# Cross-attention scores: separate query and key projections, two heads in the row halves of the array

## The chip, the core and the metric

The kernel runs on one core of one Trainium2 chip. The metric is device time in microseconds (us) of one execution. PE is TensorE, DVE is VectorE, ACT is ScalarE, POOL is GpSimd, and SP is the engine whose queue issues most DMAs. TensorE takes a float32 product as two instructions; "float32r" operands take one each.

## The reference, cut to what matters

One decoder layer on 64 sequences of 128 tokens with 128 features: causal self-attention with one head, cross-attention with 16 heads of 64 to a context of 120 rows of 96 features (plus one learned null key and value), and a mixture of eight experts of which each token takes two. After each part x is added and the sum normalized.

```python
x = _layernorm(x + _L0_attn_ref(x, L0_attn_Wq, L0_attn_Wk, L0_attn_Wv), axis=-1)
x = _layernorm(x + _L0_xattn_ref(x, ctx_768, mask_BxS2_bf1, ...), axis=-1)
x = _layernorm(x + _L0_ffn_ref(x, L0_ffn_Wg, L0_ffn_W1, L0_ffn_W2), axis=-1)
# cross-attention, inside _L0_xattn_ref:
x = layer_norm(x, g_norm)
q = x @ Wq                                    # 128 -> 16 heads of 64
k, v = jnp.split(context @ Wkv, 2, axis=-1)   # 96 -> 16 heads of 64 each
k = jnp.concatenate([nk, k], axis=2)          # 121 keys with the null key
v = jnp.concatenate([nv, v], axis=2)
sim = jnp.einsum('bhid,bhjd->bhij', q * sqrt_scale, k * sqrt_scale)
sim = jnp.where(full_mask[:, None, None, :], sim, max_neg)
attn = jax.nn.softmax(sim, axis=-1)
out = jnp.einsum('bhij,bhjd->bhid', attn, v) # then @ Wout and a layer norm
```

## The kernel before, in words

Sequences (called batches in the code, index k) are worked in 16 groups of four (g). The order on every engine is written out by hand, and engines wait for each other through counting semaphores. All engines run `group(g)` for g = 0 to 16 (`all_groups`, L284); groups 2 to 14 are a loop.

**Cross-attention scores.** For each head the kernel multiplies Wq and Wk once, in the setup, into one matrix G of 128 x 98 (L1188 to L1195; the 98 columns are 96 context features, a null column and a mask column). Per group, `project` (L1149) forms A = G^T x1 for all 16 heads, each as three float32r products of 512 columns (`mm3`, L1096): high part by high part, low by high, high by low. ScalarE copies each result out with `keep_A` (L632), which adds 1 in the mask row. The context comes as rows, is turned on TensorE with `turn_ctx` (L1142), and VectorE copies, casts and subtracts it into high and low parts in `keep_ctxT` (L834). `score` (L1206) is then one float32 product per head, 98 rows deep, 128 queries by 121 keys; the mask comes with it through the mask row and column.

**One batch on TensorE** (`group`, L1226): turn the eight probability tiles of the first half of the heads of the batch before (`turn_probs`); `score` the first eight heads of this batch; form its values from the context (L1264); the output product of the batch two before (L1273); weigh the values with the turned probabilities (`weigh`, L1218, whose 64 columns use the two column halves of the array); turn the second half; `score` the second eight heads; weigh again. Between these stand the steps of the next group's self-attention: its x is turned in batch 0 (`self_xT`), projected in batch 0 (`self_AV`), scored in batch 1, turned in batch 1, weighed in batch 2; x1 is turned in batch 3 amid the second scores (`turn_x1`), and all 16 projections of the next group follow in batch 3, in the four banks of two PSUM pairs in turn.

**Softmax.** For each half of the heads VectorE takes the maxima (L885) and subtracts them (L888), ScalarE takes the exponential (`exp_half`), VectorE sums (L895) and takes reciprocals, and GpSimd scales the probabilities (`norm_probs`, L513) before TensorE turns them.

**Routing.** The experts of a group's tokens are chosen in batch 3 (`route_top2`), ranked by the last TensorE products of the group (L1331 to L1339), read by VectorE in batch 0 of the next group (`route_ranks`, L962; `route_slots`, L1001), and scattered by GpSimd with indirect DMAs, four in batch 0 and four in batch 1 (`scatter`, L516). GpSimd also does the variance roots (`rsqrt`).

**DMA.** SP's queue loads context and x of later groups in `group` (L346), each as soon as its buffer is free.

Lines with the names above are printed here.

Of the kernel before, what the change touches and what calls it, by code (L numbers as in the profile page):

```python
# [30 lines left out]
F32 = mybir.dt.float32  # L31
# [12 lines left out]
CA = C + 2  # L44
NULL_ROW, MASK_ROW = C, C + 1
GB = 4
NG = B // GB
HH = H // 2
HB = HH // 2
X, K2, FI = 8, 2, 256  # L50
# [47 lines left out]
def decoder(nc, x, ctx_in, mask, wq_s, wk_s, wv_s, g_norm, null_kv, wq_c, wkv, wout, g_out, wg, w1, w2, out):  # L98
    with ExitStack() as stack:
# [27 lines left out]
        row_bias = sb("row_bias", [CA, 1])  # L127
        wqk = sb("wqk", [D, D])
        wv_self = sb("wv_self", [D, D])
        G_hi, G_lo = sb("G_hi", [D, H, CA], F32R), sb("G_lo", [D, H, CA], F32R)  # L130
        wv_aug = sb("wv_aug", [CA, H * E])
        wv_hi, wv_lo = sb("wv_hi", [CA, H * E], F32R), sb("wv_lo", [CA, H * E], F32R)
# [4 lines left out]
        mask_u8 = sb("mask_u8", [B, S2], U8)  # L137
        mask_f = sb("mask_f", [B, S2])
        maskT = sb("maskT", [S2, B])
# [19 lines left out]

        ctx_rows = sb("ctx_rows", [KEYS, GB, CA])  # L160
        ctxT = sb("ctxT", [CA, GB, KEYS])
        ctxT_hi, ctxT_lo = sb("ctxT_hi", [CA, GB, KEYS], F32R), sb("ctxT_lo", [CA, GB, KEYS], F32R)
        A = sb("A", [128, H, GB, T])
# [32 lines left out]
        for name in """self_in cross_in small_in wout_in ffn_in mask_in ident_set unused_set rows_set token_no zero_set consts setup_T setup_Ts setup_qk setup_G setup_Gs setup_mask setup_done wv_split  # L196
                       x_in ctx_in xs_filled ys_filled x2_saved scattered
                       scores_done v_done PT_done a_done pv_done wout_done
                       xT_done sA_done sV_done sS_done sPT_done sPV_done x1T_done ctxT_done x2T_done logits_done rank_done
                       shifted_done totals_done out_centred out_var r2_done  # L200
                       sS_masked r1_done r1_var x1_done x2_done mask_col picked_done rank_read slots_done dlt_done r2_var
                       probs_done probs_normed v_kept PT_kept a_kept OT_kept
                       xT_kept sA_kept sV_kept sP_done sPT_kept x1T_kept ctxT_kept x2T_kept logits_kept ex_done
                       out_rstd x1_rstd x1_norm x2_rstd x1_saved x1T_split ctxT_split
                       dve_chain pool_chain act_chain waited""".split():
            s[name] = sem(name)


        with ExitStack() as early:
            def eb(name, shape, dt=F32):  # L210
                return early.enter_context(nc.sbuf_tensor(name, shape, dt))

            wq_a, wk_a = eb("wq_a", [D, D]), eb("wk_a", [D, D])
            wqT_a, wkT_a = eb("wqT_a", [D, D]), eb("wkT_a", [D, D])
            wq_sb = eb("wq_sb", [D, H * E])
            wk_aug = eb("wk_aug", [CA, H * E])
            wg_sb = eb("wg_sb", [X, D])
            wqT, wkT = eb("wqT", [128, 8, D]), eb("wkT", [128, 8, CA])
# [6 lines left out]

        flat_A = A[:].rearrange("p h b t -> p (h b t)")
        place_A = [0]

        def in_A(*shape):
            at, size = place_A[0], shape[0] * shape[1]  # L230
            place_A[0] = at + size
            assert place_A[0] <= H * GB * T
            return flat_A[:, at:at + size].rearrange("p (r n) -> p r n", n=shape[1])

        act_u = in_A(2, SG)
        hid = [in_A(2, SG) for _ in range(2)]
        yg = [in_A(4, D) for _ in range(2)]
        xg = [in_A(4, DW) for _ in range(RING)]
# [8 lines left out]
        yb = [flat_A[:, i * 2 * GB * D:(i + 1) * 2 * GB * D].rearrange("p (b j d) -> p b j d", j=2, b=GB) for i in range(TRING)]  # L247
# [27 lines left out]
        CTX_SLOT = 6  # L275

        def slot_of(h):
            return h if h < CTX_SLOT else h + 1

        def bank(slot):  # L280
            pair = ps_w if slot % 4 < 2 else ps_t
            return pair[:CA, slot % 2, :]
# [28 lines left out]
        def _(sp):  # L311
            sp.dma_start(x_raw[:], x[0:GB].rearrange("b t d -> t b d")).then_inc(s["x_in"], 16)
            for dst, src in ((wq_a[:], wq_s), (wk_a[:], wk_s), (wv_self[:], wv_s)):
                sp.dma_start(dst, src).then_inc(s["self_in"], 16)
            sp.dma_start(wg_sb[:], wg).then_inc(s["self_in"], 16)
            for dst, src in ((wq_sb[:], wq_c), (wk_aug[0:C, :], wkv[:, 0:H * E])):
                sp.dma_start(dst, src).then_inc(s["cross_in"], 16)
            sp.dma_start(mask_u8[:], mask).then_inc(s["mask_in"], 16)
            sp.wait_ge(s["zero_set"], 1)

            sp.dma_start(ctx_rows[0:S2, :, 0:C], ctx_in[0:GB].rearrange("b j c -> j b c")).then_inc(s["ctx_in"], 16)

            for dst, kv in ((wk_aug, 0), (wv_aug, 1)):
                sp.dma_start(dst[NULL_ROW:NULL_ROW + 1, :].rearrange("o (h e) -> o h e", h=H),
                             null_kv[kv:kv + 1, :].unsqueeze(1).broadcast_to([1, H, E])).then_inc(s["small_in"], 16)
            sp.dma_start(g_col[:], g_norm.rearrange("(d o) -> d o", o=1)).then_inc(s["small_in"], 16)
            sp.dma_start(g_out_bc[:], g_out.rearrange("(o d) -> o d", o=1).broadcast_to([T, D])).then_inc(s["small_in"], 16)
            sp.dma_start(wv_aug[0:C, :], wkv[:, H * E:2 * H * E]).then_inc(s["small_in"], 16)
# [14 lines left out]
            sp.wait_ge(s["r1_done"], 1)  # L343
            sp.dma_start(x_raw[:], x[GB:2 * GB].rearrange("b t d -> t b d")).then_inc(s["x_in"], 16)

            def group(g):  # L346
                def batches(dram, i):
                    part = dram[i * GB:(i + 1) * GB] if isinstance(i, int) else dram[bass.ds(i * GB, GB)]
                    return part.rearrange("b j c -> j b c")

                if more(g):
                    sp.wait_ge(s["ctxT_done"], g + 1)
                    sp.dma_start(ctx_rows[0:S2, :, 0:C], batches(ctx_in, g + 1)).then_inc(s["ctx_in"], 16)
                if isinstance(g, int) and g == 0:
                    preset_slots()
                if routes(g):
# [90 lines left out]
        def _(pool):  # L447
# [6 lines left out]
            chain.link(pool.memset(wk_aug[C:CA, :], 0.0))  # L454
            chain.link(pool.memset(wv_aug[C:CA, :], 0.0))
            chain.link(pool.memset(ctx_rows[:], 0.0))
            null_mark = ctx_rows[:, :, NULL_ROW:NULL_ROW + 1]
            chain.link(pool.affine_select(out=null_mark, in_=null_mark, pattern=[[0, GB], [0, 1]], compare_op=ALU.not_equal,
                                          fill=1.0, base=-S2, channel_multiplier=1))
            chain.link(pool.memset(zeros[:], 0.0))  # L460
            chain.link(pool.memset(neg_half[:], -0.5))
            chain.link(pool.memset(unused[:], 0.0))
            pool.memset(taken[:], 0.0).then_inc(s["zero_set"], 1)
            for t in (causal, row_bias):
                chain.link(pool.memset(t[:], 0.0))
            for t in (before, ones_b):
                chain.link(pool.memset(t[:], 1.0))

            chain.link(pool.affine_select(out=causal[:], in_=causal[:], pattern=[[-1, T]], compare_op=ALU.is_ge,
                                          fill=MASKED, base=0, channel_multiplier=1))  # L470
# [4 lines left out]
            chain.link(pool.affine_select(out=row_bias[:], in_=row_bias[:], pattern=[[0, 1]], compare_op=ALU.not_equal,  # L475
                                          fill=1.0, base=-MASK_ROW, channel_multiplier=1))
# [20 lines left out]
            def split(hi, lo, whole, done):  # L497
                alone(pool)
                chain.link(pool.tensor_copy(hi, whole))
                alone(pool)  # L500
                pool.tensor_tensor(lo, whole, hi.bitcast(F32), ALU.subtract).then_inc(done, 1)

            self_norm(0)

            pool.wait_ge(s["small_in"], 16 * 5)
            split(wv_hi[:], wv_lo[:], wv_aug[:], s["wv_split"])
# [17 lines left out]
            def group(g):  # L524
                for k in range(GB):
# [77 lines left out]
        def _(act):  # L603
# [3 lines left out]
            def self_xT(g):  # L607
                act.wait_ge(s["xT_done"], g + 1)
                copy(xT[:].rearrange("p b t -> p (b t)"), ps_w[:, F, :]).then_inc(s["xT_kept"], 1)

# [21 lines left out]
            def keep_A(g, heads):  # L632
# [794 lines left out]
```

## Time and profile before

| | |
|---|---|
| three timed executions, us | 1398.14, 1393.51, 1394.04; median 1394.04 |
| profiled execution, span, us | 1398.6 |
| instructions | 28169 |
| busy share of the span | PE 88%, weight loads 76%, DVE 69%, ACT 54%, POOL 50% |
| costliest group on PE | L1207 scores, 2048 instructions, 256.3 us busy |
| costliest on POOL | L513 scaling of the probabilities, 128 times, 231.1 us |
| costliest on DVE | L888, L885 and L895, 128 times each, 149.3, 148.0 and 147.9 us |

The span is that of one execution under the hardware profiler, from its first to its last instruction; its own time isn't listed apart from the three above. Of the span, the attention stage fills about 33 to 1025 us and its last outputs run on a little beyond; the experts follow, and in the last 68 us the results are combined, without TensorE. A row of the timeline merges equal neighbours: it starts where the first of them starts and its length runs to the end of the last, so the distance between the starts of two rows is what the first occupies on a busy TensorE.

### The profile page before, as it was taken

The page shows a single profiled execution, that of the slowest core. Times are in us where ns is not written, and L with a number is a line of the kernel's source. Part 1 is how long each engine was busy: PE and PEld are TensorE (multiplying, and loading weights), DVE is VectorE, ACT ScalarE, POOL GpSimd, SP SyncE. Part 2 cuts the span into 40 slices and gives each one's busy share as a digit, 9 for nine tenths or more (in the row PEclk, how much of TensorE's full clock was granted, in tenths as well). Part 3 has the DMA queues.
Part 4 walks back from the last instruction along what each step waited for, and adds up shares of the span by engine and source line. Part 5 has one row for each costly group of instructions (what it writes and reads, how often), then busy time and mean ns, then how long its engine had stood idle before and what let it go on. Part 6 is the DMA issues. An engine that isn't in the chain of part 4 may idle for free. (4 is left out here: it accounts for less than half of the span.)

```text
span 1398.6 us, 28169 instructions
## 1 busy us (share of the span) xinstructions
PE 1231.4 (88%) x9719; PEld 1065.7 (76%) x9719; DVE 958.5 (69%) x2083; ACT 751.0 (54%) x1143; POOL 702.6 (50%) x800
## 2 busy tenths in 40 slices
PE   5999999999999999999999999999985199999800
PEld 4788888888788888888888888888884188888700
DVE  3576787878787877878787878778774245455456
ACT  2666656565756666565656566665642133333225
POOL 3233363637354453635363644536354357777766
PEclk7999999999999999999999999999988599999955
DMA  3750300000000000000000000000000223333368
GB/s 81 311 210 21 136 24 14 30 5 30 13 23 17 24 15 20 23 13 30 5 30 13 23 15 26 15 20 23 0 24 10 67 61 91 94 94 86 112 204 250
DMA packets 74218, 80.57 MB, mean 58 GB/s; under 512 B 15954, under 2 KB 58467, under 8 KB 74176
## 3 DMA queue, kind: packets, MB, share of 16 engines
q1 hardware_dynamic: 64960, 63.08, 14.4%
q0 software_dynamic: 9216, 16.94, 3.7%
q8 instruction: 25, 0.41, 0.1%
q14 instruction: 17, 0.14, 0.0%
HBM read 35.64 MB, written 46.43 MB: 59 GB/s over the span
## 5 line engine op out<-in xcount | busy, mean ns | idle before, releaser
L513 POOL TENSOR_TENSOR P<-P,rec 128x968 f32<-128x968 f32 x128 | 231.1, 1805 | 317.6 <-DVE rec L897 317.4
L1207 PE MATMUL ps_scores<-ctxT,A 98*128 98x121 f32 x2048 | 256.3, 277 | 6.5 <-DVE shifted L888 5.6
L1207 PEld LDWEIGHTS ps_scores<-ctxT,A 98*128 98x128 f32 x2048 | 241.5, 193 | 12.4 <-DVE shifted L888 9.1
L885 DVE TENSOR_REDUCE top<-ps_scores 128x8 f32<-128x968 f32 x128 | 148.0, 1156 | 105.0 <-PE ps_scores L1207 103.3
L574 POOL DMA_INDIRECT result_rows<-A x160 | 156.9, 981 | 71.3 <-issue 67.3
L519 POOL DMA_INDIRECT routed_rows<-routed,slot x128 | 128.9, 1007 | 120.5 <-DVE slot L938 80.0
L659 ACT ACTIVATE P<-shifted,rn 128x968 f32<-128x968 f32 x128 | 141.0, 1101 | 84.1 <-DVE shifted L888 82.3
L895 DVE TENSOR_REDUCE total<-P 128x8 f32<-128x968 f32 x128 | 147.9, 1156 | 27.0 <-ACT P L659 24.0
L1094 PE MATMUL ps_turned<-ident,P 128*121 128x128 f32 x1024 | 147.4, 288 | 21.6 <-POOL P L513 21.3
L1094 PEld LDWEIGHTS ps_turned<-ident,P 128*121 128x121 f32 x1024 | 122.6, 186 | 42.4 <-POOL P L513 24.9
L888 DVE TENSOR_TENSOR shifted<-ps_scores,top 128x968 f32<-128x968 f32 x128 | 149.3, 1166 | 5.5
L605 ACT ACTIVATE PT<-ps_turned 121x1024 f32<-121x1024 f32 x128 | 130.7, 1021 | 39.0 <-PE ps_turned L1094 39.0
L1221 PE MATMUL ps_values<-PT,V 121*64 121x128 f32 x2048 | 144.3, 281 | 1.3 <-ACT PT L605 1.1
L1273 PEld LDWEIGHTS ps_work<-wout_sb,OT 128*128 128x128 f32 x1024 | 125.2, 193 | 6.6 <-ACT OT L605 0.9
L1221 PEld LDWEIGHTS ps_values<-PT,V 121*64 121x64 f32 x2048 | 109.6, 137 | 24.7 <-issue 12.9
L1273 PE MATMUL ps_work<-wout_sb,OT 128*128 128x128 f32 x1024 | 125.8, 276 | 0.7 <-ACT OT L605 0.7
L636 ACT ACTIVATE A<-ps_work,row_bias 98x512 f32<-98x512 f32 x144 | 96.0, 693 | 39.7 <-PE ps_work L1100 39.3
L605 ACT ACTIVATE V<-ps_values 121x1024 f32<-121x1024 f32 x64 | 65.6, 1025 | 92.0 <-PE ps_values L1100 92.0
L1045 DVE TENSOR_TENSOR A<-A,ps_work 128x1024 f32<-128x1024 f32 x40 | 48.9, 1221 | 79.0 <-PE ps_work L1100 79.0
L605 ACT ACTIVATE OT<-ps_values 128x512 f32<-128x512 f32 x128 | 75.5, 590 | 49.3 <-PE ps_values L1221 48.9
L744 ACT ACTIVATE A<-ps_values 128x1024 f32<-128x1024 f32 x40 | 41.1, 1027 | 97.2 <-PE ps_values L1100 97.2
L484 POOL TENSOR_SCALAR lne_o<-mv_o 128x1 f32<-128x1 f32 x64 | 15.9, 248 | 123.9 <-DVE mv_o L968 123.9
(209 smaller groups left out, 2349.1 us busy)
## 6 DMA issues: line engine op xcount, KB each, us to landing
routed_rows<-unused SPq DMA_DIRECT2D x20, 520.0 KB, 6.2
A<-routed_rows SPq DMA_DIRECT2D x40, 260.0 KB, 2.7
result_rows<-zeros SPq DMA_DIRECT2D x16, 512.0 KB, 6.1
A<-result_rows SPq DMA_DIRECT2D x16, 512.0 KB, 5.8
x_raw<-in_x_dram SPq DMA_DIRECT2D x16, 256.0 KB, 2.8
tokens_x<-routed SPq DMA_DIRECT2D x16, 256.0 KB, 2.3
P<-tokens_x SPq DMA_DIRECT2D x16, 256.0 KB, 4.5
out_dram<-P SPq DMA_DIRECT2D x16, 256.0 KB, 4.0
```

Source lines behind the costliest of these rows:

```text
L513: pool.tensor_tensor(part, part, rec[half][:].unsqueeze(2).broadcast_to([T, HH, KEYS]), ALU.mult).then_inc(s["probs_normed"], 1)
L519: pool.indirect_dma_start(out=xs_d, out_offset=bass.IndirectOffsetOnAxis(ap=slot[:, j, b:b + 1], axis=0), in_=routed[:, j, b, :], in_offse ...
L574: pool.indirect_dma_start(out=ys_d, out_offset=bass.IndirectOffsetOnAxis(ap=xg[u % RING][:, r, D:D + 1].bitcast(I32), axis=0), in_=yg[u % ...
L605: return nc.scalar.activation(dst, src, ACT.Copy, **kw)
L659: nc.scalar.activation(P[k % 2][:, HH * half:HH * (half + 1), :].rearrange("p h j -> p (h j)"), shifted[half][:].rearrange("p b h j -> p ( ...
L885: chain.link(v.tensor_reduce(top[:], scores, AX_X, ALU.max))
L888: v.tensor_tensor(shifted[half][:], scores, top[:].unsqueeze(3).broadcast_to([T, 2, HB, KEYS]), ALU.subtract).then_inc(s["shifted_done"], 1)
L895: chain.link(v.tensor_reduce(total[half][:], part, AX_X, ALU.add))
L1094: return nc.tensor.transpose(dst, src, ident[:rows, :rows])
L1207: last = mm(ps_s[:, i // HB, KEYS * (i % HB):KEYS * (i % HB + 1)], A[:CA, HH * half + i, k, :], ctxT[:, k, :], start=True, stop=True)
L1221: last = mm(ps_v[E * (i % 2):E * (i % 2 + 1), half, T * (i // 2):T * (i // 2 + 1)], V[par][:, HH * half + i, :], PT[:, i, :], start=True, ...
L1273: last = mm(ps_w[:, W, 0:D], OT[:, j, :], wout_sb[:, j, :], start=(j == 0), stop=(j == 7))
```

## The change

- Queries and keys are projected separately. `project` makes eight key projections (pairs of heads, from the 96-row context, 480 columns) and eight query projections (pairs of heads, from x1, 512 columns). ScalarE copies them into `kT` and `qT` with two heads in the two partition halves (`keep_kq`). The null key is written into `kT` once. The scale and g_norm go into Wq in the setup; G is gone.
- `score` issues two 64-row products per step, one in each row half of the array, into one bank each. Ahead of each half's scores, `mask_scores` starts the accumulation in both banks with a bf16 product of a selector (`sel`, which picks the batch's row) and the mask (`mask_b`).
- The host passes x and the context transposed too. `self_xT` and `turn_ctx` and ScalarE's copy of xT are gone; SP loads xT, x and context one after the other, each with its own wait.
- The context's split moves from VectorE to GpSimd (`split_ctx`), in batch 3 ahead of `norm_probs` of the first half; GpSimd also copies the selector of the next group (`select`) behind it.
- The rank products move from the end of a group to batch 0 of the next, behind the first scores; `route_ranks` moves behind the output norm; x1's turns move behind the last scores; the order of the projections' banks is swapped.
- In the setup the weights come transposed from the host, the turns of weights and mask are gone, and two key projections run ahead of x1's turns. The null value row is loaded into both V tiles once, so that values are 120 rows and not 121.

```diff
 def project(g, parts):
+    for i in parts:
+        if i >= 4:
+            pe.wait_ge(s["a_kept"], g * H + (i - 3))
+        if i < HP:
+            at = slice(2 * E * i, 2 * E * (i + 1))
+            mm3(bank(i)[:, 0:GB * S2], (wk_hi[:, at], wk_lo[:, at]),
+                (ctxT_hi[:].rearrange("p b j -> p (b j)"),
+                 ctxT_lo[:].rearrange("p b j -> p (b j)"))).then_inc(s["a_done"], 1)
+        else:
+            at = slice(2 * E * (i - HP), 2 * E * (i - HP + 1))
+            mm3(bank(i), (wq_hi[:, at], wq_lo[:, at]),
+                (x1T_hi[:].rearrange("p b t -> p (b t)"),
+                 x1T_lo[:].rearrange("p b t -> p (b t)"))).then_inc(s["a_done"], 1)
+def mask_scores(k):
+    for b in range(2):
+        mm(ps_s[:, b, 0:HB * KEYS].rearrange("p (i j) -> p i j", i=HB), sel[E * b:E * (b + 1), k, :],
+           mask_b[E * b:E * (b + 1), :].unsqueeze(1).broadcast_to([E, HB, KEYS]), start=True, stop=False)
 def score(k, half, i):
-    last = mm(ps_s[:, i // HB, KEYS * (i % HB):KEYS * (i % HB + 1)], A[:CA, HH * half + i, k, :], ctxT[:, k, :],
-              start=True, stop=True)
-    if i == HH - 1:
+    for b in range(2):
+        last = mm(ps_s[:, b, KEYS * i:KEYS * (i + 1)], qT[E * b:E * (b + 1), HB * half + i, k, :],
+                  kT[E * b:E * (b + 1), HB * half + i, k, :], start=False, stop=(i == HB - 1))
+    if i == HB - 1:
         last.then_inc(s["scores_done"], 1)
 # group(g) on TensorE
     wait(pe, s["shifted_done"], cnt)
-    for i in range(HH):
+    mask_scores(k)
+    for i in range(HB):
         score(k, 0, i)
-    if k == 0:
-        pe.wait_ge(s["ctxT_split"], g + 1)
+    if k == 0 and places(g):
+        rank(g - 1)
...
-    if k == 0 and more(g):
-        if places(g):
-            pe.wait_ge(s["rank_read"], g - 1)
-        self_xT(g + 1)
...
     if k == 3 and more(g):
-        pe.wait_ge(s["x1T_split"], g + 2)
-        if q:
-            pe.wait_ge(s["out_centred"], done - 1)
-        project(g + 1, range(0, 4))
+        pe.wait_ge(s["ctxT_split"], g + 2)
+        project(g + 1, range(0, 2))
     weigh((k + 1) % 2, 1, HB, HH)
     if k == 3 and more(g):
-        project(g + 1, range(4, CTX_SLOT))
-        pe.wait_ge(s["a_kept"], g * H + (H + CTX_SLOT - 3))
-        turn_ctx(g + 1)
-        project(g + 1, range(CTX_SLOT, H))
-        pe.wait_ge(s["a_kept"], g * H + (H + 13))
+        pe.wait_ge(s["x1T_split"], g + 2)
+        if q:
+            pe.wait_ge(s["out_centred"], done - 1)
+        project(g + 1, range(2, H))
 # GpSimd
+def split_ctx(g):
+    pool.wait_ge(s["ctx_in"], g * 16 + 16)
+    pool.tensor_copy(ctxT_hi[:], ctxT[:]).then_inc(s["ctx_hi_set"], 1)
+    pool.wait_ge(s["ctx_hi_set"], g + 1)
+    pool.tensor_tensor(ctxT_lo[:], ctxT[:], ctxT_hi[:].bitcast(F32), ALU.subtract).then_inc(s["ctxT_split"], 1)
 # group(g) on GpSimd
+    if k == 3 and more(g):
+        pool.wait_ge(s["v_done"], GB * g + GB)
+        split_ctx(g + 1)
     if c:
         norm_probs(cnt + 1, k % 2, 0)
+    if k == 3 and more(g):
+        pool.wait_ge(s["scores_done"], 2 * GB * (g + 1))
+        select(g + 1)
 # group(g) on SP
+    if ahead:
+        load_xT(g + 2)
     if routes(g):
         ...
-    if not isinstance(g, int) or g + 2 < NG:
-        sp.wait_ge(s["r1_done"], g + 2)
-        sp.dma_start(x_raw[:], batches(x, g + 2)).then_inc(s["x_in"], 16)
+    if ahead:
+        load_x(g + 2)
+        load_ctx(g + 2)
```

## Rows read from the trace of the kernel before

**Rows 1.** Busy time by stage: length, busy us by engine (instructions), granted clock, DMA

```profile
0.00:33.03 33.03, 17.51 (x90) 14.40 (x90) 11.33 (x31) 7.68 (x18) 10.78 (x36) 0.72 0.34 86
33.03:90.73 57.70, 53.73 (x390) 45.07 (x391) 34.63 (x68) 35.01 (x52) 19.09 (x19) 0.95 0.58 227
90.73:153.43 62.70, 62.44 (x511) 53.97 (x512) 44.48 (x85) 40.09 (x61) 22.59 (x27) 1.00 0.38 132
...
924.83:989.08 64.25, 62.64 (x526) 54.24 (x525) 50.47 (x112) 40.47 (x62) 30.99 (x35) 1.00 0.05 15
```

**Rows 2.** Timeline of TensorE in one steady group: start us, length us, what

```profile
560.43 0.60 PE L1094 MATMUL ps_work<-ident,x_raw 128*128 128x128 f32 x4
560.96 1.09 PE L1221 MATMUL ps_values<-PT,V 121*64 121x128 f32 x16
561.99 1.14 PE L1094 MATMUL ps_turned<-ident,P 128*121 128x128 f32 x8
562.96 1.94 PE L1207 MATMUL ps_scores<-ctxT,A 98*128 98x121 f32 x16
564.74 1.03 PE L1111 MATMUL ps_work<-xT,wqk 128*128 128x512 f32 x2
...
576.94 1.14 PE L1094 MATMUL ps_turned<-ident,P 128*121 128x128 f32 x8 [1.31 <-POOL P L513]
...
582.69 2.05 PE L1207 MATMUL ps_scores<-ctxT,A 98*128 98x121 f32 x16 [0.31 <-DVE shifted L888]
...
595.14 2.05 PE L1207 MATMUL ps_scores<-ctxT,A 98*128 98x121 f32 x16
...
603.63 0.60 PE L1094 MATMUL ps_work<-ident,x 128*128 128x128 f32 x4
604.07 1.50 PE L1207 MATMUL ps_scores<-ctxT,A 98*128 98x121 f32 x12
605.50 0.66 PE L1221 MATMUL ps_values<-PT,V 121*64 121x128 f32 x8
606.09 0.48 PE L1098 MATMUL ps_work<-x1T_hi,G_hi 128*98 128x512 f32 x1
...
611.10 0.58 PE L1094 MATMUL ps_turned<-ident,ctx_rows 121*98 121x121 f32 x4
611.44 0.47 PE L1098 MATMUL ps_turned<-x1T_hi,G_hi 128*98 128x512 f32 x1
...
618.43 0.18 PE L1337 MATMUL ps_work<-picked,before 128*128 128x8 bf16 x1
...
618.80 1.11 PE L1094 MATMUL ps_turned<-ident,P 128*121 128x128 f32 x8
```

**Rows 3.** Timeline of VectorE in the same group

```profile
564.94 1.17 DVE L885 TENSOR_REDUCE top<-ps_scores 128x8 f32<-128x968 f32 x1 [1.09 <-PE ps_scores L1207]
...
568.98 0.16 DVE L938 SCALAR_TENSOR_TENSOR slot<-over,slot_f 128x8 int32<-128x8 f32 x1
...
581.47 1.17 DVE L888 TENSOR_TENSOR shifted<-ps_scores,top 128x968 f32<-128x968 f32 x1
...
592.72 1.17 DVE L885 TENSOR_REDUCE top<-ps_scores 128x8 f32<-128x968 f32 x1 [0.46 <-PE ps_scores L1207]
```

**Rows 4.** Timeline of GpSimd in the same group

```profile
570.08 1.13 POOL L519 DMA_INDIRECT routed_rows<-routed,slot  x1 [5.13 <-DVE slot L938]
...
575.06 1.82 POOL L513 TENSOR_TENSOR P<-P,rec 128x968 f32<-128x968 f32 x1
...
603.52 0.58 POOL L485 TENSOR_TENSOR rs_o<-lne_o,neg_half 128x1 f32<-128x1 f32 x1
```

**Rows 5.** Timeline of all engines in the start, TensorE's rows

```profile
9.55 1.91 PE L1113 MATMUL ps_work<-wv_self,xT 128*128 128x128 f32 x8
...
16.56 1.96 PE L1119 MATMUL ps_work<-xT,sA 128*128 128x128 f32 x8
...
18.86 2.03 PE L1193 MATMUL ps_values<-wkT,wqT 64*128 64x98 f32 x16
```

More of the change, by code:

```diff
@@ L319, in _ @@
[L319 to L326, printed above, removed]
+            sp.dma_start(wqT_a[:], wqT_s).then_inc(s["self_in"], 16)
@@ new lines, in _ @@
+            sp.dma_start(wq_f[:], wq_c).then_inc(s["wq_in"], 16)
+            sp.dma_start(x_raw[:], x[0:GB].rearrange("b t d -> t b d")).then_inc(s["x_in"], 16)
+            for half in range(2):
+                sp.dma_start(mask_u8[B * half:B * (half + 1), :], mask).then_inc(s["mask_in"], 16)
+                sp.dma_start(null_k[E * half:E * (half + 1), :], null_kv[0].rearrange("(e o) -> e o", o=1)).then_inc(s["mask_in"], 16)
+            sp.dma_start(wv_f[:], wkv[:, H * E:2 * H * E]).then_inc(s["wv_in"], 16)
@@ new lines, in select @@
+            def select(g):
+                alone(pool)
+                of = ident_b[:, g * GB:(g + 1) * GB] if isinstance(g, int) else ident_b[:, bass.ds(g * GB, GB)]
+                pool.tensor_copy(sel[:], of.unsqueeze(2).broadcast_to([128, GB, T])).then_inc(s["sel_set"], 1)
+            chain.link(pool.memset(causal[:], 0.0))
+            chain.link(pool.affine_select(out=causal[:], in_=causal[:], pattern=[[-1, T]], compare_op=ALU.is_ge,
+                                          fill=MASKED, base=0, channel_multiplier=1))
@@ L460, in _ @@
+            chain.link(pool.memset(neg_half[:], -0.5))
+            chain.link(pool.memset(mask_b[:], 0.0))
+            chain.link(pool.memset(ident_b[:], 0.0))
+            for half in range(2):
+                chain.link(pool.affine_select(out=ident_b[:], in_=ident_b[:], pattern=[[-1, B]], compare_op=ALU.not_equal,
+                                              fill=1.0, base=-B * half, channel_multiplier=1))
             chain.link(pool.memset(zeros[:], 0.0))
-            chain.link(pool.memset(neg_half[:], -0.5))
@@ L495, in self_norm @@
                 rsqrt(rn1[:, 1, :], lnt[:, 2, :], lnt[:, 0, :]).then_inc(s["x1_norm"], 1)
[L497 to L501, printed above, removed]
-            self_norm(0)
-            pool.wait_ge(s["small_in"], 16 * 5)
-            split(wv_hi[:], wv_lo[:], wv_aug[:], s["wv_split"])
+            self_norm(0)
+            pool.wait_ge(s["wv_in"], 16)
+            pool.tensor_copy(wv_hi[:], wv_f[:]).then_inc(s["wv_split"], 1)
+            pool.wait_ge(s["wv_split"], 1)
+            alone(pool)
+            pool.tensor_tensor(wv_lo[:], wv_f[:], wv_hi[:].bitcast(F32), ALU.subtract).then_inc(s["wv_split"], 1)
             def norm_probs(m, par, half):
@@ L1183, in _ @@
-            turn(ps_s[:S2, 1, 128:128 + B], mask_f[:]).then_inc(s["setup_T"], 1)
+            pe.wait_ge(s["ident_set"], 1)
+            self_PT(0)
+            self_PV(0)
             pe.wait_ge(s["consts"], 1)
             mm(ps_s[:, 0, 0:1], before[:], ones_b[:, 0:1], start=True, stop=True).then_inc(s["token_no"], 1)
-            pe.wait_ge(s["setup_Ts"], 3)
-            for half in range(2):
-                ps = ps_v if half == 0 else ps_t
-                for i in range(HB):
-                    for b in range(2):
-                        h = HH * half + 2 * i + b
-                        last = mm(ps[:, b, CA * i:CA * (i + 1)], wqT[E * b:E * (b + 1), h // 2, :],
-                                  wkT[E * b:E * (b + 1), h // 2, :], start=True, stop=True)
-                last.then_inc(s["setup_G"], 1)
@@ L1221, in weigh, with rank @@
                     last = mm(ps_v[E * (i % 2):E * (i % 2 + 1), half, T * (i // 2):T * (i // 2 + 1)],
-                              V[par][:, HH * half + i, :], PT[:, i, :], start=True, stop=True)
+                              V[par][:, HH * half + i, :], PT[:, HB * (i % 2) + i // 2, :], start=True, stop=True)
                 if end == HH:
                     last.then_inc(s["pv_done"], 1)
+            def rank(g):
+                pe.wait_ge(s["picked_done"], g)
+                pe.wait_ge(s["logits_kept"], g)
+                ranks = ps_w[:, F, 0:(GB + 1) * X]
+                for b in range(GB + 1):
+                    for a in range(min(b + 1, GB)):
+                        last = mm(ranks[:, X * b:X * (b + 1)], (before if a == b else ones_b)[:], picked[:, a, :],
+                                  start=(a == 0), stop=(a == min(b, GB - 1)))
+                last.then_inc(s["rank_done"], 1)
             def group(g):
@@ L1293, in group @@
                         pe.wait_ge(s["shifted_done"], cnt + 1)
-                        for i in range(HH):
+                        mask_scores(k)
+                        for i in range(HB):
                             score(k, 1, i)
-                            if k == 3 and more(g) and i == 1:
-                                if routes(g):
-                                    pe.wait_ge(s["logits_kept"], g)
-                                turn_x1(g + 1)
+                        if k == 3 and more(g):
+                            if routes(g):
+                                pe.wait_ge(s["logits_kept"], g)
+                            turn_x1(g + 1)
                     if k == 0 and more(g):
```

328 lines of the change are left out of this document (132 added, 196 removed).

## The prediction

> **What bounds the kernel now.** I read the span by stages first, then one steady group instruction by instruction on TensorE, and then the VectorE and GpSimd rows that its waits name. The stages [rows 1] show three parts: a start of 33 us in which TensorE works half the time, the attention stage of sixteen groups, regular up to 989.08, and behind it a routed feed-forward and combining tail that the change leaves alone. From the third group on, a group takes 64.25 us and TensorE is busy for 62.64 of them, VectorE for 50.47, ScalarE for 40.47, GpSimd for 30.99. At first sight TensorE alone is the bound, and the granted clock is full (1.00, which is 2.4 GHz) from 90.73 on. But a busy share is a mean. The one group followed in [rows 2] has two waits that matter: the turns of batch 1's second probability half start at 576.94 after 1.31 us of waiting for GpSimd, and the scores of batch 2 start at 582.69 after 0.31 us of waiting for VectorE. Behind both stands one chain [rows 3, 4]: VectorE takes the maxima of batch 0's second half at 564.94 (it waited 1.09 us for TensorE), subtracts them, computes the slots until 569.14; GpSimd then issues four scatters (the first at 570.08) and only at 575.06 scales those probabilities, 1.82 us; its variance root follows, then VectorE's residual with its statistics, and last VectorE subtracts the maxima of batch 1's second half, from 581.47 to 582.64. From 564.94 to 582.69, 17.75 us, this chain contains no TensorE work that the change shortens. So I cut the group in five and ask of each piece what ends it.
>
> **Do the row halves run side by side?** The kernel before already has 64-row float32 products in the two row halves, in the setup [rows 5]: 16 of them (each float32 product is two instructions) keep TensorE 2.03 us; just before, 8 full-height ones with the same 128 stationary columns take 1.96 us. Both lie in the start, whose mean granted clock is 0.72 [rows 1]. Sixteen in the time of eight: two halves cost as much as one. The new scores issue the same kind in the same alternation, to two banks.
>
> **One half of a batch's scores (eight heads).** Before: 16 instructions from 562.96 to 564.74, 1.78 us, so 0.111 each [rows 2]. After: 16 instructions in 8 slots, 8 x 0.111 = 0.89 us. Added is the mask product, two bf16 instructions of 484 columns, one per row half. No such row exists. The nearest are the projections: 30 instructions of 512 columns from 611.44 to 618.43, 0.233 each; by columns that is 0.22 if the halves overlap and 0.44 if they don't, and it can't be below zero, as it is added work. I take 0.21, near the side that [rows 5] show.
>
> Added too are changes of tiling. Before, the scores use the full array like the turns ahead of them. The weighted sums, which use column halves, show what a change costs [rows 2]: a block of 16 takes 1.03 us (560.96 to 561.99), a block of 8 takes 0.59 (605.50 to 606.09), so 8 more cost 0.44 and 0.15 is fixed; four turns ahead of a block take 0.53 (560.43 to 560.96) instead of 0.44 (603.63 to 604.07), and eight turns behind one take 0.97 (561.99 to 562.96) instead of 8 x 0.11 = 0.88. That is 0.15 + 0.09 + 0.09 = 0.33 us for going in and out. After: 0.89 + 0.21 + 0.33 = 1.43 us, 0.35 less than 1.78. Bounds: 1.10 without a price for the change, 1.65 with the mask halves one after the other.
>
> This is where a page speaks against the change: the Trainium skill, TensorEngine Tiling (Array Packing), section Tiling Modes, says that a change of tiling mode drains the array. The trace agrees, 0.33 us per block. The skill's TensorE: Matmul & The Clock Gate, Part 2, puts a drain at about 128 cycles, an estimate of 0.05 us each at 2.4 GHz; by it the block would be 1.21 us and each half save 0.57. The rows decide; the sum uses 0.33.
>
> **Other TensorE work of a group** [rows 2]. The four turns of x go (0.53, from 560.43 to 560.96). The four turns of the context go (611.10 to 611.44, 0.34). Eight of 16 projections have 480 columns instead of 512: 24 x 0.233 x 32/512 = 0.35. The rank products (618.43 to 618.80, 0.37) move from a group's end behind batch 0's first scores. In all TensorE loses 8 x 0.35 + 0.53 + 0.34 + 0.35 = 4.0 us a group.
>
> **Moved off TensorE.** The context split goes from VectorE (where keeping, casting and subtracting it came after the group's last scores) to GpSimd, behind batch 3's variance root and ahead of its first probability scaling. A GpSimd pass over 968 columns takes 1.82 us [rows 4], so two passes over 480 cost at most 1.8; as the second reads two tensors and the cast one, I take 1.4. Queued behind it is that scaling, needed only at 618.80; waiting for it are the key projections. The selector copy is another GpSimd pass of 512 columns, under 1 us, in the idle time before 618. ScalarE loses the xT copy and evacuates as many banks as before; at 40.47 of 64.25 I cost it at nothing. On SP, the loads of xT, x and context are queued behind one another with waits that fall in batches 1, 2 and 3 of a group; each load is first used a batch or more later. If one came late it would delay a whole group, but the DMA share there is 0.05 [rows 1].
>
> **The five pieces of a group.**
> 1. Batch 0, from its turns (618.80 less 64.25, that is 554.55) to VectorE's maxima at 564.94: 10.39 us, ended by TensorE. TensorE saves 2 x 0.35 + 0.53 and gets the ranks, 0.86 net. VectorE was idle for 1.09 at that point, but now takes the rank sums after the output norm, some 0.4 later in its order than before. I take 0.6.
> 2. 564.94 to 582.69, 17.75: the scatter chain. Two halves of scores in it are shorter; TensorE merely waits longer. 0.
> 3. 582.69 to 595.14 (batch 3's scores), 12.45: VectorE is late throughout except at 592.72, where it waited 0.46 for TensorE [rows 3]. TensorE comes 0.7 sooner, VectorE takes over after 0.46. I take 0.46.
> 4. 595.14 to 606.09 (projections), 10.95: TensorE saves 2 x 0.35 = 0.7 here and starts 0.46 sooner, but the key projections need the split. GpSimd ended the root ahead of it at about 604.1 in the old time; 604.1 - 0.46 + 1.4 is 605.0, against 604.9 for TensorE (606.09 less 0.46 and 0.7). With the split at 1.8 it is 605.4. I take 0.5, between the two.
> 5. 606.09 to 618.80, 12.71: the projections. Context turns 0.34, ranks 0.37, narrower keys 0.35 go: 1.06.
>
> The sum is 0.6 + 0 + 0.46 + 0.5 + 1.06 = 2.6 us a group. There are 13 such groups from 153.43 to 989.08 (13 x 64.28 = 835.65): 34 us. The first two stretches (57.70 and 62.70 us) have no scatters, and in the second TensorE is busy for 62.44 [rows 1]: 3 us each, 6. After 989.08 one more set of projections and one group: 2.
>
> **The start.** Self-attention's scores began at 16.56 because the weight turns ahead of them waited for their DMAs, although TensorE's value products ended at about 11.5 (9.55 + 1.91) [rows 5]: 5 us. The turns of the weights and of x, which kept the first self products behind them, are gone: 2 us by their own rows' lengths, bounded by 0 and 3. The combined weights' 32 products in row halves (2.03 us for the first 16) and VectorE's three passes on each half go, and two key projections run before x1 is there: 3 us more, from 1 to 5. In all 10 of the 33.03 us at which x1's turns began; from 6 to 13.
>
> 34 + 6 + 2 + 10 = 52 us. The profiled execution's span is 1398.6; it lies beside the slowest timed run (1398.14) and 4.6 above the median. 1398.6 - 52 = 1346.6 for an execution like it; from the median 1394.04, **1342 us**.
>
> **Rivals.**
> - *TensorE alone sets the pace.* For it: busy for 62.64 of 64.25. Then all 4.0 us a group count: 13 x 4.0 + 8 + 4 + 10 = 74, 1320 us. Against it: piece 2, which no TensorE work ends.
> - *VectorE and GpSimd take back more.* VectorE is idle for 13.8 us of a group, mostly beside the projections. If the split on GpSimd holds the key projections up by another microsecond and piece 1 is ended by VectorE, a group gains 1.0: 13 + 2 + 10 = 25, 1369 us.
> - *Slower: the row halves don't overlap* when they accumulate on the mask product in one bank at the full clock. A block would then be 1.78 + 0.44 + 0.33 = 2.55 us, 0.77 more, times 8, less 1.2 for the turns and narrow keys: 5.0 us a group. Times 16, less 10 at the start: 1394 + 70 = 1464. It decides once a block costs more than 1.78 + 1.2/8 = 1.93. Against it stand [rows 5]; for it only that these rows neither accumulate nor run at full clock.
> - *The change hides itself wholly* (start shorter, groups longer by as much): 1394.
>
> **How the numbers follow.** Forecast (1330 to 1357) 0.56; TensorE alone 0.17; VectorE and GpSimd 0.18; no change 0.04; slower 0.05. The range 1312 to 1376 leaves out the slower and no-change cases, and of the two others some 0.1. Within 0.3% is what a measurement of this kernel can't tell from no change (1390 to 1398). Faster 0.91, the same 0.04, slower 0.05.
>
> **What would show it.** Each score block: mask and eight heads in about 1.4 us from the turns to the next full-array work, the two halves' instructions starting within hundredths of a microsecond; blocks near 2.5 mean the slower rival. Group period about 61.7; the wait of batch 1's turns for GpSimd grown from 1.31 to about 1.7 and the distance from batch 0's second maxima to batch 2's scores still 17.7; if that distance shrinks, piece 2 was wrong. A TensorE wait at the first key projection for GpSimd's split of up to half a microsecond; more speaks for the second rival. x1's first turns at about 23 us. The granted clock still 1.00 through the groups: with more waiting on TensorE it could fall, as it did in part of the start [rows 1], and then every number of a group would be wrong.

## The result, and the profile after

The changed kernel takes **1347.37 us** (median of four executions, 1345.27 to 1347.75); the kernel before, run beside it, takes 1395.87 (1393.51 to 1398.14). The ratio is 0.9651, with a 95% interval from 0.9634 to 0.9668: 48.5 us less, where 52 were forecast. The profiled execution took 1347.06 us and its span is 1345.3, against 1398.6 before, 53.3 less; the pieces below are compared between these two spans.

The first view is the busy time by stage of the kernel after, in the columns of [rows 1]: the start, the first two groups, and one steady group.

```profile
0.00:25.02 25.02, 11.25 (x39) 8.15 (x39) 8.89 (x27) 6.61 (x14) 11.17 (x37) 0.76 0.61 177
25.02:80.14 55.12, 49.09 (x404) 40.68 (x404) 32.11 (x64) 32.69 (x51) 19.57 (x20) 0.92 0.48 188
80.14:139.20 59.06, 57.47 (x521) 48.87 (x519) 43.77 (x81) 38.15 (x60) 25.15 (x30) 1.00 0.42 142
882.74:944.61 61.87, 57.97 (x535) 49.26 (x533) 49.66 (x108) 38.26 (x60) 33.18 (x38) 1.00 0.05 16
```

Against [rows 1] the start is 8.0 us shorter, the first two groups 2.6 and 3.6. The thirteen steady groups take 61.96 us on average instead of 64.28 (this one 61.87 against 64.25). In it TensorE is busy for 4.7 us less, but half of that has become waiting: it idles for 3.9 us, where it idled for 1.6. What it waits for stands in the groups of TensorE's instructions of the same stretch (busy us and mean ns of one; then idle time ahead of them and what ended it):

```profile
L1073 PE MATMUL ps_turned<-ident,P 128*121 128x128 f32 x64 | 9.0, 283 | 1.9 <-POOL P L528 1.9
...
L1077 PE MATMUL ps_values<-wv_hi,ctxT_hi 96*120 96x512 f32 x8 | 3.5, 437 | 0.4 <-ACT OT L626 0.4
L1154 PE MATMUL ps_scores<-mask_b,sel 64*128 64x484 bf16 x16 | 3.0, 376 | 1.0 <-DVE shifted L872 1.0
L1077 PE MATMUL ps_turned<-ctxT_hi,wk_hi 96*128 96x480 f32 x4 | 1.6, 406 | 0.7 <-POOL ctxT_lo L468 0.7
```

Now the timeline of TensorE through one steady group, to lay beside [rows 2]:

```profile
508.83 1.14 PE L1073 MATMUL ps_turned<-ident,P 128*121 128x128 f32 x8
509.89 0.38 PE L1154 MATMUL ps_scores<-mask_b,sel 64*128 64x484 bf16 x2
510.11 1.05 PE L1159 MATMUL ps_scores<-kT,qT 64*128 64x121 f32 x16
511.09 0.66 PE L1073 MATMUL ps_work<-ident,x 128*128 128x128 f32 x4
...
513.02 0.48 PE L1077 MATMUL ps_turned<-ctxT_hi,wk_hi 96*128 96x480 f32 x1 [0.69 <-POOL ctxT_lo L468]
...
524.59 1.03 PE L1073 MATMUL ps_turned<-ident,P 128*121 128x128 f32 x8
...
546.26 1.14 PE L1073 MATMUL ps_turned<-ident,P 128*121 128x128 f32 x8 [1.85 <-POOL P L528]
...
552.01 0.38 PE L1154 MATMUL ps_scores<-mask_b,sel 64*128 64x484 bf16 x2 [0.74 <-DVE shifted L872]
...
564.12 0.38 PE L1154 MATMUL ps_scores<-mask_b,sel 64*128 64x484 bf16 x2 [0.19 <-DVE shifted L872]
...
574.91 0.48 PE L1077 MATMUL ps_turned<-ctxT_hi,wk_hi 96*128 96x480 f32 x1 [0.70 <-POOL ctxT_lo L468]
```

A half's scores with the mask now start at 509.89 and the next work at 511.09: 1.20 us for the block, where the sixteen full-height instructions alone took 1.78. The turns ahead of it occupy 1.06 (508.83 to 509.89) and not 0.97, and the self-attention's first product, which stands behind a block in batch 0, grew by the same 0.09 (0.96 instead of 0.87), so the whole is 1.38. The wait at batch 1's turns has grown from 1.31 to 1.85 and the one at batch 2's scores from 0.31 to 0.74. Three waits are new: 0.70 for GpSimd's context split, 0.19 for VectorE at batch 3's scores, and 0.35 for ScalarE's copy ahead of batch 2's values (553.62).

The same group on VectorE and on GpSimd (timelines, as in [rows 3, 4]):

```profile
534.29 1.17 DVE L869 TENSOR_REDUCE top<-ps_scores 128x8 f32<-128x968 f32 x1
561.70 1.17 DVE L869 TENSOR_REDUCE top<-ps_scores 128x8 f32<-128x968 f32 x1
```

```profile
572.36 0.58 POOL L503 TENSOR_TENSOR rs_o<-lne_o,neg_half 128x1 f32<-128x1 f32 x1
572.89 0.58 POOL L465 CAST ctxT_hi<-ctxT 96x480 fp32r<-96x480 f32 x1
573.65 1.20 POOL L468 TENSOR_TENSOR ctxT_lo<-ctxT,ctxT_hi 96x480 fp32r<-96x480 f32 x1 [0.18 <-POOL ctxT_hi L465]
```

Batch 0's second maxima (534.29) and batch 2's second (561.70) start without an idle time ahead of them: VectorE is late where it had waited 1.09 and 0.46 for TensorE [rows 3]. From 534.29 to batch 2's scores at 552.01 it is 17.72 us; before it was 17.75. Nothing that the change did on TensorE moved this chain.

### The profile page after: what moved, and what is told of

It is laid out like the page before. It is cut to its first block and busy times, and to the rows that moved or that the text cites. A ratio compares the mean times of both kernels' runs of the same rounds, so it can differ in the third digit from the quotient of the medians.

```text
span 1345.3 us, 28337 instructions
## 1 busy us (share of the span) xinstructions
PE 1158.9 (86%) x9795; PEld 988.3 (73%) x9795; DVE 938.5 (70%) x2016; ACT 714.6 (53%) x1124; POOL 736.6 (55%) x846
## 5 line engine op out<-in xcount | busy, mean ns | idle before, releaser
L595 POOL DMA_INDIRECT result_rows<-kT,qT x160 | 156.8, 980 | 71.9 <-issue 70.1
L1159 PEld LDWEIGHTS ps_scores<-kT,qT 64*128 64x128 f32 x2048 | 142.4, 197 | 2.4
L1159 PE MATMUL ps_scores<-kT,qT 64*128 64x121 f32 x2048 | 141.0, 279 | 0.0
L626 ACT ACTIVATE V<-ps_values 120x1024 f32<-120x1024 f32 x64 | 65.6, 1025 | 80.0 <-PE ps_values L1079 80.0
L1024 DVE TENSOR_TENSOR kT<-qT,ps_work 128x1024 f32<-128x1024 f32 x40 | 48.8, 1221 | 78.6 <-PE ps_work L1079 78.6
L755 ACT ACTIVATE qT<-ps_values 128x1024 f32<-128x1024 f32 x40 | 41.1, 1028 | 97.1 <-PE ps_values L1079 97.1
L972 DVE SCALAR_TENSOR_TENSOR r<-centred,rs_o,x_late 128x128 f32<-128x128 f32 x48 | 68.2, 1420 | 20.6 <-POOL rs_o L503 20.6
```

The lines of the kernel that those rows point to most:

```text
L595: pool.indirect_dma_start(out=ys_d, out_offset=bass.IndirectOffsetOnAxis(ap=xg[u % RING][:, r, D:D + 1].bitcast(I32), axis=0), in_=yg[u % ...
L626: return nc.scalar.activation(dst, src, ACT.Copy, **kw)
L1159: last = mm(ps_s[:, b, KEYS * i:KEYS * (i + 1)], qT[E * b:E * (b + 1), HB * half + i, k, :], kT[E * b:E * (b + 1), HB * half + i, k, :], s ...
```

## The experiments

My theory behind the result: TensorE's saving counts only in the pieces of a group that TensorE ends; the scatter chain does not move; and the score blocks are short because the two row halves work at the same time. The main rival is TensorE alone as the bound, by which every microsecond on it counts alike. Ratios are against the kernel before, with 95% intervals; a period is the mean distance between the first x1 turns of successive groups, over the thirteen steady ones.

### Equal extra work in two places

An extra set of three value products, 0.69 us of TensorE, goes once into batch 0, where TensorE should be late, and once into batch 1, inside the scatter chain.

```diff
-                        for j in range(2):
+                        for j in ((0, 0, 1) if k == 0 else (0, 1)):   # second kernel: k == 1
```

> The changed kernel with three more products (0.69 us, the first half of the value projection done twice) in batch 0 of every group, between the first scores and the output product. By the five pieces: batch 0 is ended by TensorE and the VectorE work right behind it, so the group gets 0.5 to 0.7 longer, 62.5 us, time about 1356 us. Rival, VectorE and GpSimd alone set the pace: period unchanged.

> The same 0.69 us of extra products, but in batch 1 of every group. By the five pieces: the way from batch 0's second maxima to batch 2's scores is the scatter chain, 17.72 us, and TensorE only waits less (1.85 us becomes about 1.2): period unchanged within 0.1, time 1347 within 3. Rival, TensorE alone sets the pace: as long as with the products in batch 0 or longer, period 62.6, time about 1357.

In batch 0: 1357.95 us, ratio 0.9723 (0.9707 to 0.9739), period 62.65, which is 0.69 more than 61.96: all of it counts. In batch 1: 1346.81, ratio 0.9635 (0.9619 to 0.9652), period 61.92: none of it counts. So pieces 1 and 2 are ended by what the prediction said, and TensorE alone as the bound is out. Pieces 3 to 5 were not padded; for piece 4 the context split below is the test.

### Do the row halves overlap, and what if they don't?

First the order: all products of one row half ahead of the other's.

```diff
-            def score(k, half, i):
+            def scores(k, half):
                 for b in range(2):
+                  for i in range(HB):
```

> The changed kernel, but the four products of the first row half are issued all ahead of the four of the second, so that neighbours share a row half and can't run beside each other. Same instructions, same result. If the overlap of the row halves carries the gain, the eight heads take 16 slots of 0.111 us instead of 8: a score block (1.20 us from the mask product to the next work) becomes about 2.05. Two such halves lengthen batch 0, batch 2 and batch 3, those in batch 1 hide behind GpSimd: group period 61.9 plus 3 to 4, about 65.5 us, as long as before the change or longer; time about 1400 us. Rival: the gain comes from the turns, the narrower keys and the start alone: period under 63, time under 1365.

It took 1371.11 us, ratio 0.9808 (0.9792 to 0.9825), period 63.11. That misses the 65.5 and also the rival's bound; the truth lies between. Its timeline on TensorE:

```profile
522.50 0.38 PE L1154 MATMUL ps_scores<-mask_b,sel 64*128 64x484 bf16 x2
522.72 1.59 PE L1160 MATMUL ps_scores<-kT,qT 64*128 64x121 f32 x16
524.24 0.66 PE L1073 MATMUL ps_work<-ident,x 128*128 128x128 f32 x4
```

The block takes 1.74 us, 0.54 more than with the pairs side by side; in one steady group (524.24 to 587.29) TensorE is busy for 62.04 us instead of 57.97, and of these 4.1 us 2.9 went into its waits (1.0 left of 3.9). The starts of the block's sixteen instructions (two a product), one by one from the trace, are two interleaved rows, each with 0.10 to 0.11 us between neighbours except one 0.21:

```
522.719 .825 .932 523.044 .155        .267        .379        .490
                              523.161        .369        .480        .592 .704 .815 .927 524.039
```

Two instructions that start 0.006 us apart (523.155 and 523.161) can hardly be of one half, where neighbours are 0.10 to 0.11 apart; so I read the second row as the other half's, begun while the first still had three to go. That the second row goes on alone to 524.039, whose record carries the signal that ends the block (in the code the second half's last instruction gives it), fits. The records don't name the half: it remains an inference.

To take the overlap away altogether, both heads of a pair were given the first half's tiles (the odd heads' scores and masks are computed from the even heads' operands, so the output differs).

```diff
-  sel[E * b:E * (b + 1), k, :], mask_b[E * b:E * (b + 1), :]
-  qT[E * b:E * (b + 1), HB * half + i, k, :], kT[E * b:E * (b + 1), HB * half + i, k, :]
+  sel[0:E, k, :], mask_b[0:E, :]
+  qT[0:E, HB * half + i, k, :], kT[0:E, HB * half + i, k, :]
```

> The changed kernel, but both heads of a step and both mask products read the first row half (the odd heads' scores come from the even heads' queries and keys). Same count and sizes, no two neighbours in different halves, so nothing can overlap. Mask 0.43 and 16 slots of 0.111: a block of 2.2 to 2.3 us instead of 1.20, and a time on the slower side of the kernel before, 1405 to 1430 us, period 65.5 to 67. Rival, the overlap is worth little and the kernel is paced by the other engines: period below 64.2, time below 1390.

1442.74 us, ratio 1.0327 (1.0308 to 1.0346): the same change without overlap is slower than before. TensorE's timeline, one block, and then two groups by stage (columns as in [rows 1]):

```profile
572.53 0.57 PE L1154 MATMUL ps_scores<-mask_b,sel 64*128 64x484 bf16 x2
572.94 1.94 PE L1159 MATMUL ps_scores<-kT,qT 64*128 64x121 f32 x16
574.81 0.18 PE L1185 MATMUL ps_work<-picked,before 128*128 128x8 bf16 x1
```

```profile
897.54:964.32 66.78, 66.38 (x533) 57.08 (x533) 47.25 (x107) 38.00 (x60) 33.10 (x38) 1.00 0.08 23
558.78:627.15 68.37, 67.98 (x533) 58.36 (x532) 47.47 (x107) 37.90 (x60) 33.13 (x38) 0.98 0.08 22
```

A block is 2.28 us (572.53 to 574.81), 1.08 more than with overlap: the mask 0.41 instead of 0.22, the scores 1.87 instead of 0.98. Eight blocks add 8.6 us to the 57.97 of busy TensorE, 66.6; the group takes 66.78, and TensorE waits for hardly anything. The period, 67.31, and the time are both above what was expected: nine steady groups take 66.8 to 67.1, four, as the second stretch with its lower clock, 68.4 (last section). What else puts the time 13 us above its range no run took apart.

### The two waits for GpSimd

The new wait of 0.70 is for the context split. The places of its first three batches are free earlier (batch 2's values, the last that need them, are formed before), so here they are split in batch 2, and only the last batch at the old place.

```diff
+def split_first(g): ... ctxT_hi[:, 0:GB - 1, :], ctxT_lo[:, 0:GB - 1, :]   # 360 columns
+def split_last(g):  ... ctxT_hi[:, GB - 1, :], ctxT_lo[:, GB - 1, :]       # 120 columns
-    split_ctx(g + 1)          # batch 3
+    split_last(g + 1)         # batch 3
+    split_first(g + 1)        # batch 2, behind its first norm_probs
```

> The changed kernel with the context split in two parts on GpSimd: batches 0 to 2 (360 columns) right behind batch 2's first probability scaling, where GpSimd is idle, and batch 3 (120 columns) at the place where all four were split. If the wait of the key projections for the split (0.70 us in each group) is on the path, it goes: period shorter by 0.5 to 0.7, 61.3 us, time about 1339. Rival: something else is late at once (x1's parts, the weighing): gain under 0.2, time 1345 or more.

1335.33 us, ratio 0.9563 (0.9547 to 0.9579), period 61.26, as expected (the time is 4 us below the forecast). In its groups of TensorE instructions the wait is gone and no other took its place; all idle groups of one steady group over 0.1 us are

```profile
L1090 PE MATMUL ps_turned<-ident,P 128*121 128x128 f32 x64 | 9.0, 283 | 1.9 <-POOL P L542 1.9
L1094 PE MATMUL ps_values<-wv_hi,ctxT_hi 96*120 96x512 f32 x8 | 3.5, 437 | 0.3 <-ACT OT L643 0.3
L1171 PE MATMUL ps_scores<-mask_b,sel 64*128 64x484 bf16 x16 | 3.0, 376 | 1.0 <-DVE shifted L889 1.0
```

The larger wait, 1.85 at the second turns of batch 1, stands behind the scatters that GpSimd issues ahead of that probability scaling. The scatters are four steps of two instructions, two steps in batch 0 and two in batch 1. Here one goes in batch 0 and three in batch 1, the first of these ahead of a scaling.

```diff
+    if k == 1 and places(g):
+        scatter(1)                       # behind the variance root, ahead of norm_probs
-    for b in range(GB // 2): scatter(b)  # batch 0
+    scatter(0)
-    for b in range(GB // 2, GB): scatter(b)
+    for b in range(2, GB): scatter(b)
```

> The changed kernel with GpSimd's first four scatters spread: two behind batch 0's first scaling as before, the two others in batch 1 behind the variance root and ahead of batch 1's first scaling. If the way from batch 0's second maxima to batch 2's scores (17.72 us) is set by the scatters ahead of the second scaling, that scaling and the root start 2.56 us sooner and the way gets about 1.9 us shorter; batch 2 gives some of it back behind the four scatters left: period 60.0 to 60.8, time 1322 to 1335. Rival: TensorE or VectorE is as late there anyway: period over 61.6, time over 1343.

1341.37 us, ratio 0.9594 (0.9578 to 0.9610), period 61.63: only 0.32 came of the 1.2 to 2.0 us that the expected period stood for, at the edge of what the rival said.

> The spread scatters and the context split in two parts together. The two waits lie in different pieces of a group, so their gains add up: period 59.4 to 60.2, time 1312 to 1325. If they don't add up, the later of the two waits takes the place of the other: as with the better one alone.

Both edits: **1330.38 us**, ratio 0.9513 (0.9497 to 0.9528), period 60.88, the fastest version, 17 us under the change. It too missed its number, by the same term as the run before. Where the scatters' gain went is on its GpSimd, VectorE and TensorE timelines:

```profile
532.64 1.13 POOL L548 DMA_INDIRECT routed_rows<-routed,slot  x1 [4.18 <-DVE slot L940]
...
535.07 1.82 POOL L542 TENSOR_TENSOR P<-P,rec 128x968 f32<-128x968 f32 x1
...
546.17 0.97 POOL L548 DMA_INDIRECT routed_rows<-routed,slot  x1 [0.30 <-issue]
547.49 1.05 POOL L517 TENSOR_TENSOR rs<-lne,neg_half 128x4 f32<-128x4 f32 x1
548.99 1.79 POOL L542 TENSOR_TENSOR P<-P,rec 128x968 f32<-128x968 f32 x1
```

```profile
548.77 2.61 DVE L960 TENSOR_SCALAR routed<-r,mv,rs 128x128 f32<-128x128 f32 x4 [1.33 <-POOL rs L517]
```

```profile
537.55 1.14 PE L1091 MATMUL ps_turned<-ident,P 128*121 128x128 f32 x8
...
542.20 1.13 PE L1091 MATMUL ps_turned<-ident,P 128*121 128x128 f32 x8 [0.34 <-POOL P L542]
...
550.83 1.14 PE L1091 MATMUL ps_turned<-ident,P 128*121 128x128 f32 x8 [1.03 <-POOL P L542]
...
555.65 0.59 PE L1091 MATMUL ps_turned<-ident,P 128*121 128x128 f32 x3 [0.87 <-POOL P L542]
```

The second turns of batch 1 (537.55) no longer wait. But GpSimd now issues the other six with only one scaling between them, up to 547.14, and behind them stand the variance root and the next scaling: VectorE waits 1.33 for that root, and TensorE 0.34, 1.03 and 0.87 at the next three sets of turns, 2.2 us for scalings where it was 1.9. From 532.64, when the slots come, to 550.78 GpSimd has work queued with no break over 0.31 us, some 18 us: this other order mostly moved the wait along the queue. The gain that came is in VectorE's part: the waits of the scores for it add up to 0.3 a group instead of 1.0. The gains of the two edits add: 0.70 and 0.32 are 1.02, and the period fell by 1.08.

## Why the prediction came out near, step by step

**Score block.** 1.43 forecast, 1.38 measured with its neighbours. The two instructions of a pair start 0.003 to 0.007 us apart in 114 of the 128 blocks and at most 0.02 in the others, as the sign for overlap said, and the mask took 0.22 for 0.21. The fixed part of the tiling change was over-sized: the block itself shows 1.20 where 0.89 + 0.21 + 0.15 makes 1.25, and 0.09 on each side was right. The one behind a block was right by luck: the prediction read 0.97 against 0.88 as the price of leaving the column halves, but in the kernel before eight turns behind the rank products, which use no halves, take 0.95 too (554.53 to 555.48). The price exists: 1.38 is nearer 1.43 than the estimate of 1.21 to which the drain figure of the Trainium skill (TensorE: Matmul & The Clock Gate, Part 2) led, so the rule of its TensorEngine Tiling (Array Packing), Tiling Modes, that a mode switch drains the array, agrees with the trace.

**Pieces of a group** (forecast gain, then measured in the group above):

| piece | gain forecast | measured |
|---|---|---|
| 1, to batch 0's second maxima | 0.6 | 0.69 (9.70 for 10.39) |
| 2, the scatter chain | 0 | 0.03 (17.72 for 17.75) |
| 3, to batch 3's scores | 0.46 | 0.34 (12.11 for 12.45) |
| 4, to the projections | 0.5 | 0.16 (10.79 for 10.95) |
| 5, the projections | 1.06 | 1.14 (11.57 for 12.71) |

The term that failed is piece 4, and in it the duration of the split. I took 1.4 us and gave 1.8 as the most; the rows show 1.96 (572.89 to 574.85): a cast of 0.58, a gap of 0.18, and a subtraction of 1.20 over half the columns of a scaling that takes 1.82. The bound went by columns alone; the subtraction costs 2.5 ns a column and the scaling 1.9. The sign I had named, a wait of up to half a microsecond at the first key projection, showed 0.70. Splitting it earlier gave back 0.70 of the period, so this cause is shown and not only argued. Piece 3 fell short by 0.12, which no run took apart. Thirteen groups gained 30.2 us where 34 were forecast.

**The start** gained 8.0 for 10. The self scores start at 10.43 instead of 16.56 [rows 5], 6.1 sooner where 5 + 2 were counted; on the way to x1 1.9 more came where 3 were. The rows of the start, TensorE and VectorE:

```profile
10.43 1.16 PE L1092 MATMUL ps_work<-xT,sA 128*128 128x128 f32 x8 [0.61 <-ACT sA L626]
...
12.36 0.69 DVE L806 TENSOR_TENSOR sS<-ps_work,causal 128x512 f32<-128x512 f32 x1 [0.55 <-POOL top L497]
...
25.02 1.12 PE L1073 MATMUL ps_work<-ident,x 128*128 128x128 f32 x4 [2.96 <-DVE x L840]
```

VectorE's mask step waits 0.55 for GpSimd's memsets of the start, and x1's turns still wait 2.96 for VectorE. The step counted TensorE's own removed work on a path that other engines end. No run took this apart.

**First groups and the end.** The first two groups gave 6.2 for 6. Behind the last x1 turns 2 were forecast and 7.1 came up to the last scatter; I had counted one set of projections and one group; 5.9 of it lies between the last x1 turns and the last scores, and why that is more than a steady group's 2.3 no run took apart. The final combining, behind GpSimd's last scatter of results, was another 2.1 shorter, but it lies between 58.0 and 60.7 us in all nine profiled kernels, so I don't put it down to the change. The sum is 8.0 + 6.2 + 30.2 + 7.1 + 2.1 = 53.6; the experts between took 0.5 longer, and the span is 53.3 shorter. So 52 was near partly by luck: terms that were too large, the start and the steady groups (5.8 together), met an end that was too small by 7.2.

**The rivals.** TensorE alone as the bound fell with the padded kernels. VectorE and GpSimd did take back half of TensorE's saving, but 2.3 us a group stayed, not 1.0. The slower rival had the right mechanism and too high a price: without overlap a block is 2.28 (2.55 in the prediction, above the 1.93 from which it decides), and that kernel takes 1442.74 where 1464 was worked out. It did not come because the halves do overlap at full clock with accumulation.

## What to carry to other kernels

Cut a period at the places where different engines end it, and give a saving only to the pieces that its engine ends; padding one place at a time with the same work (0.69 us here: all of it in one place, none in the other) tests such a cut cheaply. Work moved to an engine that looks idle is sized from a row of the same operation, and its place in that engine's queue matters as much as its length: the same split, cut in two and issued earlier, was worth 12 us. Where an engine's queue is full from the moment its input arrives, as GpSimd's 18 us were, another order moved most of the wait instead of removing it (0.32 of 1.85 us came); less work there would be the next thing to try, and no run did.

## What the hardware showed that I had not expected

**Products of the other row half ran ahead of their turn.** In the kernel with the halves in turn, blocks took 1.74 us, between 1.20 with the pairs side by side and 2.28 without overlap, and by the spacing of their starts the second half began before the first had issued its last three. The Trainium skill (TensorE: Matmul & The Clock Gate, Part 2) says that the matmuls stay in program order and only weight loads move ahead. By that rule the second half's products could not start before the first half's last one; the starts in this trace, as read above, say otherwise, and the measurement decides. Alternating the halves is still worth 0.54 a block.

**The clock fell within the steady groups.** From 38.6 to 1025 us the kernel before kept its full clock; in the kernel after, eight of the thirteen steady groups show a few microseconds at half clock (granted 0.5, 1.2 of 2.4 GHz), each close behind the grown wait at batch 1's turns. The stretch of one fall (busy time view), and TensorE's timeline through it:

```profile
238.20:241.40 3.20, 3.20 (x28) 2.66 (x26) 2.98 (x5) 1.14 (x2) 2.72 (x3) 0.50 0.06 21
```

```profile
236.54 1.14 PE L1073 MATMUL ps_turned<-ident,P 128*121 128x128 f32 x8 [1.87 <-POOL P L528]
237.61 0.38 PE L1154 MATMUL ps_scores<-mask_b,sel 64*128 64x484 bf16 x2
237.83 1.65 PE L1159 MATMUL ps_scores<-kT,qT 64*128 64x121 f32 x16
239.42 1.11 PE L1073 MATMUL ps_work<-ident,sP 128*128 128x128 f32 x4
240.46 1.59 PE L1173 MATMUL ps_values<-PT,V 121*64 121x128 f32 x16
241.98 1.13 PE L1073 MATMUL ps_turned<-ident,P 128*121 128x128 f32 x8
243.04 0.38 PE L1154 MATMUL ps_scores<-mask_b,sel 64*128 64x484 bf16 x2
```

The weighing takes 1.52 us to the next row (240.46 to 241.98) where it took 1.03 in [rows 2], and TensorE comes to batch 2's scores at 243.04 without a wait, where in a group at full clock it waits 0.74 for VectorE (552.01). The fall mostly fills waiting: six of the eight groups with one take 61.85 to 61.93, the other two 62.16 and 62.17, and four of the five without one 61.87 to 61.90 (the fifth, the first steady group, 62.14). The price depends on what bounds the group: in the kernel without overlap, where TensorE hardly waits, groups with a fall take 68.37 and those without 66.78, 1.6 us each. The prediction had feared that every number of a group would be wrong if the clock fell; here it fell where it cost 0.3 us at most. In the fastest version, where no wait at these turns is over 1.03, no fall shows in the steady groups.

The wait alone does not explain the falls. The five groups without one wait as long there (1.9 to 2.1), and in the kernel without overlap the four falls come while TensorE works without a break: in the 8 us ahead of each it has no idle time over 0.1 us. There each fall stands just behind batch 3's first score block and the eight gating products; the rows of one of them stretch from 617.84 on:

```profile
616.93 1.06 PE L1221 MATMUL ps_work<-wgT,x2T 128*128 128x8 f32 x8
617.84 0.51 PE L1077 MATMUL ps_values<-wv_hi,ctxT_hi 96*120 96x512 f32 x1
618.15 0.62 PE L1078 MATMUL ps_values<-wv_hi,ctxT_lo 96*120 96x512 f32 x1
```

What sets a fall off stays open.
